# Projection stage: seven of the 32 batches multiplied as plain float32 instead of as a high and a low part

## The chip, the cores and the metric

The kernel runs on one core of a Trainium2 chip. The metric is the device time of one execution in microseconds (us); several executions of the same kernel are timed and their median is given. The engines are TensorE (PE in the profile; PEld is its weight load), VectorE (DVE), ScalarE (ACT), GpSimd (POOL) and SyncE (SP), which issues the DMA transfers here.

## The reference, cut to what matters

The input is 32 batches of 512 tokens with 256 features, float32. A state-space layer comes first and a quantised projection second. The projection needs the maximum over all batches (`gamma`) before its first product, so it is a stage of its own at the end.

```python
x = x + _L0_attn_ref(_layernorm(x), ...)          # first stage, all 32 batches
x = x + _L0_ffn_ref(_layernorm(x), weight, ln_gamma, ln_beta)

def _L0_ffn_ref(x, weight, ln_gamma, ln_beta):
    mu, var = jnp.mean(x, -1, keepdims=True), jnp.var(x, -1, keepdims=True)
    xn = (x - mu) * jax.lax.rsqrt(var + LN_EPS) * ln_gamma + ln_beta
    beta = jnp.mean(jnp.abs(weight))
    w_q = jnp.clip(ste_round(weight / (beta + EPS)), -1.0, 1.0)
    gamma = jnp.max(jnp.abs(xn))
    xq = jnp.clip(xn * QB / gamma, -QB + EPS, QB - EPS)
    y = jnp.einsum('bsd,du->bsu', xq, w_q)
    return y * (gamma * beta / QB)
```

## The kernel before

The first stage takes the 32 batches through the state-space layer, leaves the result of most of them in memory outside the core, and keeps a running maximum. The projection stage then goes over the 32 batches again, with batch `s` in one of 5 tiles `xc` (128 x 2 x 512), 4 pairs of split tiles, and 12 tiles for the rows that are loaded and stored. For one batch ScalarE normalises the rows, TensorE transposes them into PSUM, the tile `xc` is filled from PSUM (by VectorE, for 8 batches by ScalarE: `EVAC_ON_ACT`), VectorE clips it, ScalarE rounds it to a high part `q_hi`, GpSimd forms the low part `q_lo` by a subtraction, TensorE multiplies both parts by the quantised weight (values -1, 0, 1), and VectorE scales the product and adds the rows. Products of float32 data are otherwise made from such pairs throughout the kernel. Each engine works through its own fixed list: in step `s` VectorE clips batch `s`, finishes batch `s-2` and empties the transposes of batch `s+4`; ScalarE splits `s`, normalises `s+5` and, for its 8 batches, empties `s+4`; TensorE projects `s-1` and transposes `s+5`. Semaphores alone tie the lists together.

Of the kernel before, what the change touches and what calls it, by code (L numbers as in the profile page):

```python
# [24 lines left out]
F32 = mybir.dt.float32  # L25
# [29 lines left out]
def build(nc, x, w1T, w2T, w3T, dlT, AT, BT, CT, DT, ffn_w, columns, gamma_row, beta_row, out):  # L55
    B, L, D = x.shape
    H = dlT.shape[1]
    CD = D // P
# [11 lines left out]
    with ExitStack() as ctx:  # L70
        def sb(name, shape, dt=F32):
            return ctx.enter_context(nc.sbuf_tensor(name, shape, dt))
# [9 lines left out]
        wq = sb("wq", [P, CD, D], F32R)  # L82
# [70 lines left out]
        def rows(flat):  # L153
# [8 lines left out]
        xc = [xs, temps[:, 4 * TT * XW:].rearrange("p (r l) -> p r l", r=CD), z_buf, gate, s_buf]  # L162
        NV = len(xc)
# [38 lines left out]
        q_norm, q_T, q_evac_v, q_evac_a, q_clip, q_hi_s, q_lo_s, q_y, q_fin = (  # L202
            sem(n) for n in ("q_norm", "q_T", "q_evac_v", "q_evac_a", "q_clip", "q_hi", "q_lo", "q_y", "q_fin"))
# [4 lines left out]
        def wait(eng, s, value):  # L208

            if isinstance(value, int) and value <= 0:  # L210
                return
            eng.wait_ge(s, value)
# [42 lines left out]
            step(B + 3, 1)  # L255

        EVAC_ON_ACT = [2, 3] + list(range(7, B - 3, 4))

        def wait_evacuated(eng, s, c):

            if s < 0:
                return
            before = sum(e < s for e in EVAC_ON_ACT)
            if s in EVAC_ON_ACT:
                eng.wait_ge(q_evac_a, CD * before + c + 1)
# [8 lines left out]
        def outside(s):  # L274
            return not 0 <= s < B
# [99 lines left out]
        def _(pe):  # L375
# [174 lines left out]
            def projection(s):  # L550
                if outside(s):
                    return
                pe.wait_ge(q_lo_s, CD * s + CD)
                wait(pe, q_fin, 2 * (s - 1))
                for i in range(TT):
                    acc = y_bank(s, i // 2)[:, (i % 2) * D:(i % 2 + 1) * D]
                    tok = slice(i * P, (i + 1) * P)
                    for k in range(CD):
                        pe.matmul(acc, q_hi[s % NQ][:, k, tok], wq[:, k, :], start=(k == 0), stop=False)
                        done = pe.matmul(acc, q_lo[s % NQ][:, k, tok], wq[:, k, :], start=False, stop=(k == CD - 1))  # L560
                    if i % 2 == 1:
                        done.then_inc(q_y, 1)
# [17 lines left out]
        def _(act):  # L580
# [130 lines left out]
            def evacuate(s):  # L711

                if outside(s) or s not in EVAC_ON_ACT:
                    return
                for c in range(CD):
                    act.wait_ge(q_T, CD * s + c + 1)
                    if s >= NV:
                        act.wait_ge(q_lo_s, CD * (s - NV) + c + 1)
                    else:
                        act.wait_ge(v_z, CD * B)  # L720
                        act.wait_ge(g_zlo, CD * B)
                    act.activation(xc[s % NV][:, c, :], hb[:, 2 * (s % 2) + c, :], ACT.Identity, scale=col("ln_gamma", c),
                                   bias=col("ln_beta", c)).then_inc(q_evac_a, 1)

            def split_hi(s):
                if outside(s):
                    return
                wait(act, q_y, 2 * (s - NQ + 1))
                for c in range(CD):
                    act.wait_ge(q_clip, CD * s + c + 1)  # L730
                    act.activation(q_hi[s % NQ][:, c, :], xc[s % NV][:, c, :], ACT.Copy).then_inc(q_hi_s, 1)
# [71 lines left out]
        def _(dve):  # L803
# [278 lines left out]
            def evacuate(s):  # L1082

                if outside(s) or s in EVAC_ON_ACT:
                    return
                for c in range(CD):
                    dve.wait_ge(q_T, CD * s + c + 1)
                    if s >= NV:
                        dve.wait_ge(q_lo_s, CD * (s - NV) + c + 1)
                    elif s == 1:  # L1090
                        dve.wait_ge(g_hlo, HD * B)
                        dve.wait_ge(a_hhi, HD * B)
                    elif s == 4:
                        dve.wait_ge(p_mix, 2 * B)
                    dve.tensor_scalar(xc[s % NV][:, c, :], hb[:, 2 * (s % 2) + c, :], col("ln_gamma", c), col("ln_beta", c),  # L1095
                                      ALU.mult, ALU.add).then_inc(q_evac_v, 1)
# [54 lines left out]
        @block.gpsimd  # L1151
        def _(pool):
            chain = [0]

            def chained(ins):
                chain[0] += 1
                ins.then_inc(g_chain_0, 1)
                pool.wait_ge(g_chain_0, chain[0])

            chained(pool.memset(ident[:, :], 0.0))  # L1160
            chained(pool.memset(ones[:, :], 1.0))
            chained(pool.memset(neg_half[:, :], -0.5))
            pool.affine_select(out=ident[:, :], in_=ident[:, :], compare_op=ALU.not_equal, fill=1.0, base=0,
                               pattern=[[-1, P]], channel_multiplier=1).then_inc(g_const, 1)

            def x_norm_of(n):

                if absent(n):
                    return
                pool.wait_ge(v_xag, n + 1)  # L1170
                wait(pool, a_xn, n)
                hold(pool)
                pool.tensor_scalar(x_tmp[:, 0, :], x_mv[:, :, 1], LN_EPS, None, ALU.add).then_inc(g_xa, 1)
                pool.tensor_scalar(x_tmp[:, 1, :], x_mv[:, :, 0], -1.0, 0.0, ALU.mult, ALU.add).then_inc(g_xa, 1)
                pool.wait_ge(g_xa, 2 * n + 2)
                pool.tensor_tensor(x_norm[:, 0, :], x_tmp[:, 0, :], neg_half[:, :], ALU.pow).then_inc(g_xb, 1)
                pool.wait_ge(g_xb, n + 1)
                pool.tensor_tensor(x_norm[:, 1, :], x_tmp[:, 1, :], x_norm[:, 0, :], ALU.mult).then_inc(g_xnorm, 1)

            def x1_norm_of(n, r):  # L1180


                if absent(n):
                    return
                pool.wait_ge(v_x1ag, n + 1)
                hold(pool)
                pool.tensor_scalar(x1_tmp[:, 0, :], x1_mv[:, :, 1], 1.0 + FFN_LN_EPS, LN_EPS * FFN_LN_EPS,  # L1187
                                   ALU.mult, ALU.add).then_inc(g_x1a, 1)
                pool.tensor_scalar(x1_tmp[:, 1, :], x1_mv[:, :, 0], -1.0, 0.0, ALU.mult, ALU.add).then_inc(g_x1a, 1)
                pool.wait_ge(g_x1a, 2 * n + 2)  # L1190
                pool.tensor_tensor(x1[:, r, :, D], x1_tmp[:, 0, :], neg_half[:, :], ALU.pow).then_inc(g_x1b, 1)
                pool.wait_ge(g_x1b, n + 1)
                pool.tensor_tensor(x1[:, r, :, D + 1], x1_tmp[:, 1, :], x1[:, r, :, D], ALU.mult).then_inc(g_x1stat, 1)

            def hidden_lo(n, r, j):
                if absent(n):
                    return
                pool.wait_ge(a_hhi, HD * n + j + 1)
                if j == 0:
                    wait(pool, p_ssm, CD * (n - 1))  # L1200
                pool.tensor_tensor(h_lo[:, r, j, :], hsum[:, j % 2, :], h_hi[:, r, j, :].bitcast(F32),  # L1201
                                   ALU.subtract).then_inc(g_hlo, 1)

            def z_lo_of(n, m):
                if absent(n):
                    return
                pool.wait_ge(a_zhi, CD * n + m + 1)
                wait(pool, p_mix, 2 * n)
                pool.tensor_tensor(z_lo[:, m, :], z_buf[:, m, :], z_hi[:, m, :].bitcast(F32), ALU.subtract).then_inc(g_zlo, 1)  # L1209

            x_norm_of(0)

            def step(t, u):
                x_norm_of(t + 1)
                hidden_lo(t - 2, u, 3)
                x1_norm_of(t - 3, 1 - u)
                z_lo_of(t - 2, 0)
                z_lo_of(t - 2, 1)
                hidden_lo(t - 1, 1 - u, 0)
                hidden_lo(t - 1, 1 - u, 1)  # L1220
                hidden_lo(t - 1, 1 - u, 2)

            run_steps(step, pool)

            def split_lo(s):
                wait(pool, q_y, 2 * (s - NQ + 1))
                for c in range(CD):
                    pool.wait_ge(q_hi_s, CD * s + c + 1)
                    pool.tensor_tensor(q_lo[s % NQ][:, c, :], xc[s % NV][:, c, :], q_hi[s % NQ][:, c, :].bitcast(F32),
                                       ALU.subtract).then_inc(q_lo_s, 1)  # L1230

            for s in range(B):
                split_lo(s)
# [31 lines left out]
```

## Time and profile before

| what | before |
| --- | --- |
| time, median of 3 (lowest to highest) | 1298.86 us (1298.21 to 1299.09) |
| time of the profiled execution | 1298.69 us |
| span of the profiled execution | 1296.9 us |
| granted TensorE clock, mean over the span | 0.984 |
| busy share of the span: PE, DVE, ACT, POOL | 94%, 97%, 72%, 42% |
| DVE busy in each 10 us from 1180 to 1290 us | 10.00 us |
| PE busy in each 10 us from 1180 to 1280 us | 7.24 to 8.61 us |
| ACT busy in each 10 us from 1180 to 1270 us | 8.17 to 9.44 us |
| POOL busy in each 10 us from 1180 to 1290 us | 5.46 to 8.85 us |

The profile is one execution. "Busy" is time in which an engine had an instruction under way, also one that is held up after it has begun. The projection stage fills the last eighth of the span, about 1165 to 1297 us. A line number such as L1131 is that of the kernel before: L1131 is the clip, L1141 the scaling and adding at the end of a batch, L1095 the emptying of transposes on VectorE, L722 the same on ScalarE, L731 the high part, L1229 the low part, L547 the transposes, L559 and L560 the products of the high and the low part.

### The profile page before, as it was taken

Reading aid. Unit: us, or ns where it says so; the run is one execution under the profiler, and the core shown is the slowest. Engines: PE = TensorE matmul, PEld = TensorE weight load, DVE = VectorE, ACT = ScalarE, POOL = GpSimd, SP = SyncE. Lnnn points to the kernel's source line nnn. Section 1 sums busy time; section 2 is a strip of 40 time slices with the busy share of each in tenths; the row PEclk is TensorE's granted clock in tenths of the full one; section 3 lists DMA queues with packets and bytes.
Section 4 is the critical chain, followed back from the end, with each engine's and each line's share of the span. In section 5 each row is a group of like instructions: output and inputs, shape, how many; then the busy total and the mean of one; then the engine's idle time right before and its main releaser. Section 6 shows DMA issues by size and latency. Waiting matters only on the chain. (4 is left out here: it accounts for less than half of the span.)

```text
span 1296.9 us, 20059 instructions
## 1 busy us (share of the span) xinstructions
PE 1215.7 (94%) x6029; PEld 1012.5 (78%) x6029; DVE 1254.2 (97%) x2031; ACT 937.3 (72%) x1560; POOL 540.6 (42%) x520
## 2 busy tenths in 40 slices
PE   3899999999999999999999999999999999967776
PEld 2688888888888888888888888888888888757775
DVE  6989999999999999999999999999999999979998
ACT  5667777777777777777777777777777776657884
POOL 1234434434443444334433434444444433326666
PEclk8899999999999999999999999999999999988999
DMA  6212122222212222212112212212222111134884
GB/s 174 70 33 66 50 62 62 62 61 62 65 49 65 65 65 65 65 50 63 53 60 62 61 62 61 64 53 61 65 65 65 49 46 53 39 125 160 281 261 162
DMA packets 103718, 102.47 MB, mean 79 GB/s; under 512 B 12288, under 2 KB 95232, under 8 KB 103680
## 3 DMA queue, kind: packets, MB, share of 16 engines
q1 hardware_dynamic: 103680, 102.02, 26.0%
q8 instruction: 17, 0.28, 0.1%
q14 instruction: 21, 0.17, 0.0%
HBM read 53.09 MB, written 32.63 MB: 66 GB/s over the span
## 5 line engine op out<-in xcount | busy, mean ns | idle before, releaser
L1201 POOL TENSOR_TENSOR h_lo<-temps,h_hi 128x512 fp32r<-128x512 f32 x128 | 216.5, 1701 | 229.1 <-ACT h_hi L616 229.1
L1209 POOL TENSOR_TENSOR z_lo<-z_buf,z_hi 128x512 fp32r<-128x512 f32 x64 | 82.0, 1300 | 226.9 <-ACT z_hi L683 226.9
L896 DVE TENSOR_TENSOR_SCAN temps<-temps 128x512 f32<-128x512 f32 x128 | 165.7, 1295 | 0.1
L916 DVE TENSOR_TENSOR_SCAN temps<-temps 128x512 f32<-128x512 f32 x128 | 154.8, 1209 | 0.0
L608 ACT ACTIVATE temps<-temps 128x512 f32<-128x512 f32 x128 | 80.6, 630 | 62.3 <-DVE temps L896 59.4
L602 ACT ACTIVATE temps<-temps 128x512 f32<-128x512 f32 x128 | 77.0, 627 | 63.9 <-DVE temps L871 63.7
L384 PE MATMUL hidden_banks<-xs_hi,dl_hi 128*128 128x512 f32 x256 | 102.2, 399 | 12.6 <-DVE xs_lo L972 11.0
L1187 POOL TENSOR_SCALAR x_tmp<-x_mv 128x4 f32<-128x4 f32 x32 | 27.4, 856 | 201.0 <-DVE x_mv L1012 201.0
L450 PE MATMUL misc_banks<-h_hi,C_hi 128*128 128x512 f32 x256 | 103.5, 404 | 5.5 <-POOL h_lo L1201 5.5
L616 ACT ACTIVATE h_hi<-temps 128x512 fp32r<-128x512 f32 x128 | 77.0, 624 | 36.3 <-DVE temps L916 36.3
L386 PE MATMUL hidden_banks<-xs_hi,dl_lo 128*128 128x512 f32 x256 | 102.2, 399 | 0.0
L386 PE MATMUL hidden_banks<-xs_hi,A_lo 128*128 128x512 f32 x256 | 102.2, 399 | 0.0
L385 PE MATMUL hidden_banks<-xs_lo,dl_hi 128*128 128x512 f32 x256 | 102.1, 399 | 0.0
L385 PE MATMUL hidden_banks<-xs_lo,A_hi 128*128 128x512 f32 x256 | 102.0, 398 | 0.0
L452 PE MATMUL misc_banks<-h_hi,C_lo 128*128 128x512 f32 x256 | 101.5, 396 | 0.0
L384 PE MATMUL hidden_banks<-xs_hi,A_hi 128*128 128x512 f32 x256 | 101.5, 396 | 0.0
L451 PE MATMUL misc_banks<-h_lo,C_hi 128*128 128x512 f32 x256 | 101.3, 396 | 0.0
L386 PE MATMUL hidden_banks<-xs_hi,B_lo 128*128 128x512 f32 x256 | 101.0, 395 | 0.0
L385 PE MATMUL hidden_banks<-xs_lo,B_hi 128*128 128x512 f32 x256 | 100.7, 393 | 0.0
L384 PE MATMUL hidden_banks<-xs_hi,B_hi 128*128 128x512 f32 x256 | 100.0, 391 | 0.0
L908 DVE SCALAR_TENSOR_TENSOR temps<-hidden_banks,cols,temps 128x512 f32<-128x512 f32 x128 | 94.5, 738 | 1.3 <-issue 0.6
L888 DVE SCALAR_TENSOR_TENSOR temps<-hidden_banks,cols,temps 128x512 f32<-128x512 f32 x128 | 94.2, 736 | 0.0
(205 smaller groups left out, 3820.8 us busy)
## 6 DMA issues: line engine op xcount, KB each, us to landing
x_in<-x SPq DMA_DIRECT2D x128, 128.0 KB, 2.6
x_res<-x SPq DMA_DIRECT2D x32, 512.0 KB, 3.5
xn<-x_in SPq DMA_DIRECT2D x496, 32.0 KB, 1.9
x_scratch<-x SPq DMA_DIRECT2D x30, 516.0 KB, 2.7
temps<-x_scratch SPq DMA_DIRECT2D x12, 516.0 KB, 4.9
out<-temps SPq DMA_DIRECT2D x12, 512.0 KB, 4.0
out<-x SPq DMA_DIRECT2D x6, 512.0 KB, 3.2
runs<-x_scratch SPq DMA_DIRECT2D x4, 516.0 KB, 4.5
```

Source lines behind the costliest of these rows:

```text
L384: pe.matmul(bank, hi, x_hi[:, k, :], start=(k == 0), stop=False)
L385: pe.matmul(bank, hi, x_lo[:, k, :], start=False, stop=False)
L386: done = pe.matmul(bank, lo, x_hi[:, k, :], start=False, stop=(last and k == kt - 1))
L450: pe.matmul(mb[:, m, :], hi, h_hi[:, r, k, :], start=False, stop=False)
L451: pe.matmul(mb[:, m, :], hi, h_lo[:, r, k, :], start=False, stop=False)
L452: done = pe.matmul(mb[:, m, :], lo, h_hi[:, r, k, :], start=False, stop=(k == HD - 1))
L888: dve.scalar_tensor_tensor(out=delta[:, j % 2, :], in0=hb[:, 3 * (j % 2) + 1, :], scalar=col("A_b", j), in1=delta[:, j % 2, :], op0=ALU.ad ...
L896: dve.tensor_tensor_scan(out=cumul[:, j % 2, :], data0=delta[:, j % 2, :], data1=delta[:, j % 2, :], initial=0.0, op0=ALU.add, op1=ALU.byp ...
L908: dve.scalar_tensor_tensor(out=gated[:, j % 2, :], in0=hb[:, 3 * (j % 2) + 2, :], scalar=col("B_b", j), in1=cumul[:, j % 2, :], op0=ALU.ad ...
L916: dve.tensor_tensor_scan(out=hsum[:, j % 2, :], data0=gated[:, j % 2, :], data1=gated[:, j % 2, :], initial=0.0, op0=ALU.add, op1=ALU.bypa ...
L1201: pool.tensor_tensor(h_lo[:, r, j, :], hsum[:, j % 2, :], h_hi[:, r, j, :].bitcast(F32), ALU.subtract).then_inc(g_hlo, 1)
L1209: pool.tensor_tensor(z_lo[:, m, :], z_buf[:, m, :], z_hi[:, m, :].bitcast(F32), ALU.subtract).then_inc(g_zlo, 1)
```

## The change

The batches 3, 7, 11, 15, 19, 23 and 27 of the projection stage (`WHOLE`) have no high and low part. TensorE waits for their clip and multiplies the clipped tile itself, in float32, by the same weights read as float32: 8 products of 256 columns for such a batch instead of 16. ScalarE and GpSimd pass over these batches in their split, and a tile `xc` of such a batch is free once its product is done.

```diff
+        WHOLE = list(range(3, B - 3, 4))
+        def split_before(s):
+            return CD * (s - sum(e < s for e in WHOLE))
+        def wait_consumed(eng, s, c):
+            if s in WHOLE:
+                eng.wait_ge(q_y, 2 * s + 2)
+            else:
+                eng.wait_ge(q_lo_s, split_before(s) + c + 1)
...
             def projection(s):
...
-                pe.wait_ge(q_lo_s, CD * s + CD)
+                whole = s in WHOLE
+                if whole:
+                    pe.wait_ge(q_clip, CD * s + CD)
+                else:
+                    pe.wait_ge(q_lo_s, split_before(s) + CD)
                 wait(pe, q_fin, 2 * (s - 1))
...
                     for k in range(CD):
+                        if whole:
+                            done = pe.matmul(acc, xc[s % NV][:, k, tok], wq[:, k, :].bitcast(F32), start=(k == 0),
+                                             stop=(k == CD - 1))
+                            continue
                         pe.matmul(acc, q_hi[s % NQ][:, k, tok], wq[:, k, :], start=(k == 0), stop=False)
                         done = pe.matmul(acc, q_lo[s % NQ][:, k, tok], wq[:, k, :], start=False, stop=(k == CD - 1))
...
             def evacuate(s):          # on ScalarE, and the same on VectorE
...
                     if s >= NV:
-                        act.wait_ge(q_lo_s, CD * (s - NV) + c + 1)
+                        wait_consumed(act, s - NV, c)
...
             def split_hi(s):
-                if outside(s):
+                if outside(s) or s in WHOLE:
                     return
...
             def split_lo(s):
+                if s in WHOLE:
+                    return
                 wait(pool, q_y, 2 * (s - NQ + 1))
                 for c in range(CD):
-                    pool.wait_ge(q_hi_s, CD * s + c + 1)
+                    pool.wait_ge(q_hi_s, split_before(s) + c + 1)
```

## Rows read from the trace of the kernel before

**Rows 1.** Timeline of DVE, clips: start us, us, engine, line, operation, shape, count
```profile
1227.04 1.00 DVE L1131 TENSOR_SCALAR xs<-xs,scal 128x512 f32<-128x512 f32 x2
...
1229.28 2.16 DVE L1131 TENSOR_SCALAR temps<-temps,scal 128x512 f32<-128x512 f32 x2
...
1234.13 1.92 DVE L1131 TENSOR_SCALAR z_buf<-z_buf,scal 128x512 f32<-128x512 f32 x2
...
1244.65 2.17 DVE L1131 TENSOR_SCALAR xs<-xs,scal 128x512 f32<-128x512 f32 x2
```

**Rows 2.** Timeline of all engines around batch 15 (low part) and projection of 14
```profile
1227.17 1.09 PE L547 MATMUL hidden_banks<-ident,x_in 128*128 128x128 f32 x8 [0.70 <-ACT x_in L707]
...
1228.02 0.36 PE L559 MATMUL hidden_banks<-wq,s_hi 128*128 128x256 f32 x1
...
1228.45 2.71 POOL L1229 TENSOR_TENSOR z_lo<-xs,z_hi 128x512 fp32r<-128x512 f32 x2 [1.15 <-ACT z_hi L731]
...
1229.87 0.28 PE L560 MATMUL hidden_banks<-wq,s_lo 128*128 128x256 f32 x1
```

More of the change, by code:

```diff
@@ L1088, in evacuate @@
                     if s >= NV:
-                        dve.wait_ge(q_lo_s, CD * (s - NV) + c + 1)
+                        wait_consumed(dve, s - NV, c)
                     elif s == 1:
```

## The prediction

> The change acts in the projection stage, which VectorE bounds: it is busy without a gap from 1180 to 1290 us, so only a shorter VectorE list shortens the stage. The edit takes no instruction from VectorE. What it can take is a hold-up. A pair of clips takes 1.00 us for batch 15, but 2.16 us for batch 16 and 1.92 us for batch 17 [rows 1]. The clip of 16 begins at 1229.28, while GpSimd is forming the low part of batch 15 from 1228.45 to 1231.16, and ends just after it [rows 2]. I read this as VectorE held by GpSimd's subtraction. Every fourth step VectorE has no transposes to empty, so its next clip comes early and meets that subtraction: batches 4, 8, 12, 16, 20 and 24. The subtractions that go are those of 3, 7, 11, 15, 19 and 23 (27 is followed by a fast clip and gives nothing). The gain is 6 x (2.16 - 1.00) = 7.0 us [rows 1].
>
> The clip of the batch after (1.92) still meets the subtraction of its neighbour. ScalarE, rid of one split, starts that subtraction a little earlier, which may give back up to about 0.3 us in each of the six: some 1 us more.
>
> TensorE must not take VectorE's place. Four batches take 1244.65 - 1229.28 = 15.4 us now [rows 1], and would take 14.2 us. A batch costs TensorE 2.1 us of projection (1228.02 to 1230.15) and 1.1 us of transposes [rows 2], 12.8 us in four. That leaves 1.4 us, so a plain projection may last 3.5 us, 0.44 us for each of its 8 products, before TensorE bounds the stage. No row shows such a product; four times the spacing of the split ones (2.1 / 16 = 0.13 us, so 0.53 us, an estimate) would take 4.2 us and cost up to 0.7 us in each four batches at worst. I take off 0.5 us in all.
>
> The sum is 1298.9 - 7.0 - 1.0 + 0.5 = 1291.4 us. The strongest way to the other side: the plain products take 1 us or more each, TensorE then bounds the four batches at 12.8 - 2.1 + 8 = 18.7 us instead of 15.4, and the time ends near 1319 us.
>
> I predict 1291.4 us, with a range of 1288.0 to 1296.0 us; chances: 0.85 faster by over 0.2%, 0.08 within 0.2%, 0.07 slower.

## The result

The change makes the kernel slower.

| | before | after |
| --- | --- | --- |
| time, median (lowest to highest), 6 runs each | 1299.26 us (1298.21 to 1301.64) | 1308.11 us (1305.87 to 1308.90) |
| ratio, with its 95% interval | | 1.0065 (1.0052 to 1.0078) |
| span of the profiled execution | 1296.9 us | 1306.4 us |
| four batches of the projection stage | 15.37 us (all of it DVE busy) | 16.99 us (13.35 us DVE busy) |

The forecast was 1291.4 us (1288.0 to 1296.0 us). The kernel became 8.9 us slower instead. Line numbers of the kernel after are those of its own text: L1151 is the clip, L1161 the scaling and adding, L1115 the emptying of transposes on VectorE, L559 the transposes, L576 the plain float32 products, L579 and L580 the split products, L727 the normalisation, L751 the high part, L1251 the low part.

The head of the page after the change, busy time and instructions of each engine:

```profile
span 1306.4 us, 20019 instructions
PE 1227.2 (94%) x6029; PEld 1024.5 (78%) x6029; DVE 1241.6 (95%) x2031; ACT 929.5 (71%) x1546; POOL 521.4 (40%) x506
```

VectorE is busy for 12.6 us less than before (1254.2 us), and yet the span is 9.5 us longer. It has the same 2031 instructions. The timeline of VectorE after the change, over the steps that answer to [rows 1] (start us, us, engine, line, operation, shapes, count, and in brackets the idle time before it and its releaser):

```profile
1231.45 1.01 DVE L1151 TENSOR_SCALAR xs<-xs,scal 128x512 f32<-128x512 f32 x2
1232.38 1.40 DVE L1161 SCALAR_TENSOR_TENSOR xn<-misc_banks,scal,xn 128x512 f32<-128x512 f32 x2
1233.70 0.99 DVE L1151 TENSOR_SCALAR temps<-temps,scal 128x512 f32<-128x512 f32 x2
1234.61 1.40 DVE L1161 SCALAR_TENSOR_TENSOR temps<-hidden_banks,scal,temps 128x512 f32<-128x512 f32 x2
1239.66 1.53 DVE L1115 TENSOR_SCALAR xs<-hidden_banks,cols 128x512 f32<-128x512 f32 x2 [3.65 <-PE misc_banks L576]
1241.11 0.99 DVE L1151 TENSOR_SCALAR z_buf<-z_buf,scal 128x512 f32<-128x512 f32 x2
```

The clips of batch 16 (`temps`, 2.16 us before) and of batch 17 (`z_buf`, 1.92 us before) now take 0.99 us each. So the hold-up that [rows 1] show is gone in both, and the second clip gave up more than was forecast. But before VectorE fills the tile `xs` for batch 20, it stands idle for 3.65 us, until the last plain product (L576) of batch 15 is done. Batch 15 lies in `xs` too. Before the change VectorE never waited there.

The waits of VectorE from 1180 to 1300 us after the change (who waited for whom: us in all, times, longest):

```profile
DVE gate L1115 <- PE misc_banks L576: 6.3, 2, 3.3
DVE xs L1115 <- PE misc_banks L576: 3.6, 1, 3.6
DVE temps L1115 <- PE misc_banks L576: 3.6, 1, 3.6
DVE s_buf L1115 <- PE misc_banks L576: 3.6, 1, 3.6
DVE z_buf L1115 <- PE misc_banks L576: 3.6, 1, 3.6
```

These are six waits of 3.0 to 3.65 us, one for each four batches, 20.7 us in all. In the same stretch of the kernel before there are 1.2 us of waits, at the very end. The timeline of all engines after the change, around one such wait (which answers to [rows 2]):

```profile
1224.74 1.15 ACT L751 ACTIVATE xs_hi<-gate 128x512 fp32r<-128x512 f32 x2 [3.88 <-DVE gate L1151]
1225.80 2.06 ACT L727 ACTIVATE x_in<-x 128x256 f32<-128x256 f32 x4
...
1227.92 1.09 PE L559 MATMUL hidden_banks<-ident,x_in 128*128 128x128 f32 x8 [2.66 <-ACT x_in L727]
...
1231.94 1.39 PE L559 MATMUL hidden_banks<-ident,x_in 128*128 128x128 f32 x8
...
1235.06 1.04 PE L559 MATMUL hidden_banks<-ident,x_in 128*128 128x128 f32 x8
...
1235.93 3.62 PE L576 MATMUL misc_banks<-wq,xs 128*128 128x256 f32 x16
...
1239.39 1.04 PE L559 MATMUL hidden_banks<-ident,x_in 128*128 128x128 f32 x8
```

Here one sees the wait travel. VectorE's clip comes late, ScalarE has waited 3.88 us for it, TensorE waits 2.66 us for ScalarE's normalisation, and TensorE then works off two projections (of batches 13 and 14) and three sets of transposes before it comes to the plain projection of batch 15, on which VectorE waits again. The projection runs from 1235.93 to 1239.39, 3.46 us for 8 products (two records for each). Three stretches of this cycle, and then a whole one (stretch: its length, busy time of PE, PEld, DVE, ACT and POOL with the number of instructions, granted clock, DMA share, GB/s):

```profile
1225.00:1227.90 2.90, 0.26 (x3) 0.06 (x1) 2.90 (x6) 2.86 (x6) 2.38 (x2) 1.00 0.17 61
1227.90:1229.20 1.30, 1.28 (x11) 1.29 (x12) 1.30 (x3) 0.79 (x2) 0.12 (x2) 1.00 1.08 292
1229.20:1232.70 3.50, 3.50 (x19) 3.50 (x18) 3.50 (x7) 3.50 (x8) 2.52 (x2) 0.51 0.87 289
...
1239.66:1256.65 16.99, 14.33 (x98) 13.67 (x97) 13.35 (x22) 12.55 (x24) 7.54 (x6) 0.90 0.70 225
```

After the idle stretch TensorE is granted half its clock (0.51, the level of 1.2 GHz) for 3.5 us. This follows four of the six idle stretches of 2.61 to 2.66 us; behind the last two (2.65 and 2.66 us) the clock stayed at 1.00. In the whole cycle VectorE is busy for 13.35 of 16.99 us; the rest is the wait.

So there were two candidates for the loss. One is the tile that is now held up to the end of a long projection. The other is TensorE itself: the longer projection in its fixed order, and the half clock.

### The profile page after: what moved, and what is told of

Its sections match the earlier page's. It is cut to its first block and busy times, and to the rows that moved or that the text cites. A ratio compares the mean times of both kernels' runs of the same rounds, so it can differ in the third digit from the quotient of the medians.

```text
span 1306.4 us, 20019 instructions
## 1 busy us (share of the span) xinstructions
PE 1227.2 (94%) x6029; PEld 1024.5 (78%) x6029; DVE 1241.6 (95%) x2031; ACT 929.5 (71%) x1546; POOL 521.4 (40%) x506
```

## The experiments

Each was timed against the kernel before.

### A sixth tile

The sixth tile takes the place of one of the twelve row slots. From batch 8 on, each tile is used again after six batches. Both places that fill a tile now hand their own batch `s` to `wait_consumed`, and no longer `s - NV`.

```diff
-        R1 = 12
+        R1 = 11
+        sixth = x1n_row[:, 0:TT * D].rearrange("p (r l) -> p r l", r=CD)
+        ring = [sixth, xc[3], xc[4], xc[0], xc[1], xc[2]]
+        def xc_of(s):
+            return xc[s % NV] if s < 8 else ring[(s - 8) % 6]
...
         def wait_consumed(eng, s, c):
+            if s == 8:
+                return
+            s -= 5 if s < 8 else 6
```

> The changed kernel with a sixth tile for the clipped batches (taken from the twelve row slots, of which eleven are left), so that the tile of a plain batch is wanted again six steps later and not five. TensorE's work and its order stay: 8 plain float32 products in each of the seven batches. Theory (the tile is held): VectorE stands still 3.65 us in each cycle of four batches before it may fill the tile that batch 3, 7, 11, ... leaves, because the tile is now free only at the end of the plain projection; with a sixth tile these waits go, TensorE does not run dry either, and the cycle falls from 17.0 us to 13.5 to 14.5 us: 1289 to 1295 us. Rival (the plain projection is too long for TensorE's fixed order: 3.46 us against 1.97 us puts the next transposes late whatever the tiles do): the cycle stays at 16 to 17 us and the time at 1303 to 1308 us, with VectorE then waiting for the transposes. If eleven row slots were too few, waits for loads would show before ScalarE's normalisation.

Measured: 1288.47 us, ratio 0.9913 (0.9893 to 0.9933). The waits of VectorE from 1180 to 1300 us, and then one cycle of four batches from its windows:

```profile
DVE runs L1167 <- PE misc_banks L586: 1.2, 2, 1.0
DVE temps L1167 <- PE misc_banks L582: 0.2, 1, 0.2
```

```profile
1223.80:1237.47 13.67, 12.96 (x98) 12.18 (x97) 13.67 (x24) 12.56 (x25) 7.57 (x6) 1.00 0.95 306
```

TensorE does the same plain products in the same order as after the change (12.96 us busy in the cycle). But no wait for a tile is left, the clock stays at 1.00, and the cycle is 13.67 us, all of it VectorE's work. The time falls from 1308.11 to 1288.47 us. The rival, that TensorE's length and order set the cycle, falls. One part of the edit, eleven row slots in place of twelve, was not run by itself; VectorE stays fully busy with it, so it can only hide a cost, not make the gain.

### The hold alone

This is the kernel before, with all splits, in which the tile of the seven batches counts as free only after the projection.

```diff
         def wait_consumed(eng, s, c):
+            if s in WHOLE:
+                eng.wait_ge(q_y, 2 * s + 2)
+            else:
+                eng.wait_ge(q_lo_s, CD * s + c + 1)
```

> The kernel before, with all its splits and split products, and one thing of the change: the tile of batches 3, 7, ..., 27 counts as free only when the projection of the batch is done, not when its low part is. Theory (the tile is held): VectorE must wait about 1.1 us for the end of the projection before it fills the tile in each of six cycles, and gets back up to 0.9 us of it because the clip behind the wait no longer meets GpSimd's subtraction: 1299 to 1306 us, and waits of VectorE for TensorE's products appear at the filling of the tile, where the kernel before has none. Rival (length and order of TensorE's work): 1298 to 1300 us and no such waits.

Measured: 1302.39 us, ratio 1.0023 (1.0013 to 1.0033). The timeline of its VectorE at batches 16, 20 and 17 (L1139 is the clip, L1103 the filling of the tile):

```profile
1229.99 2.17 DVE L1139 TENSOR_SCALAR temps<-temps,scal 128x512 f32<-128x512 f32 x2
...
1234.65 1.53 DVE L1103 TENSOR_SCALAR xs<-hidden_banks,cols 128x512 f32<-128x512 f32 x2 [1.17 <-PE misc_banks L568]
1236.09 0.99 DVE L1139 TENSOR_SCALAR z_buf<-z_buf,scal 128x512 f32<-128x512 f32 x2
```

The wait appears with the hold alone, 1.17 us behind a split projection, where the plain one gave 3.65 us. The clip of batch 17 falls from 1.92 to 0.99 us though its neighbour's subtraction is still made: the late start takes it past the subtraction. The clip of batch 16 keeps its 2.17 us, as the subtraction of batch 15 is still there.

### TensorE kept busy in its idle stretch

```diff
             def transposes(s):
...
+                if s - 7 in WHOLE:
+                    for c in range(CD):
+                        wait_evacuated(pe, s - 2, c)
+                    for i in range(20):
+                        pe.transpose(hb[:, 2 * (s % 2), (i % TT) * P:(i % TT + 1) * P], ident[:, :], ident[:, :])
```

> The changed kernel with 20 extra transposes of the identity (their result is overwritten) in the place in every fourth step where TensorE stood idle for 2.66 us. Theory (the idle stretch is followed by a half clock: a granted clock of 0.51 from 1229.2 to 1232.7 in the changed kernel, in which a projection takes 3.2 instead of 2.0 us): the granted clock stays at 1.00 through the cycle, the cycle falls from 17.0 to about 15.5 us, and the time to 1298 to 1301 us. The waits of VectorE for the held tile stay, somewhat over 3 us each. Rival (the half clock does not lie on the path that sets the cycle, or comes whatever TensorE does in that stretch): 1306 to 1309 us.

Measured: 1305.74 us, ratio 1.0048 (1.0031 to 1.0065). The windows of its trace, then its timeline:

```profile
1225.00:1229.00 4.00, 3.58 (x33) 3.34 (x32) 4.00 (x8) 3.46 (x8) 2.85 (x3) 1.00 0.73 230
1229.20:1232.70 3.50, 2.75 (x24) 2.56 (x23) 3.50 (x7) 3.50 (x7) 1.16 (x1) 1.00 0.89 275
```

```profile
1223.81 2.34 PE L556 MATMUL hidden_banks<-ident 128*128 128x128 f32 x20
...
1230.24 1.09 PE L564 MATMUL hidden_banks<-ident,x_in 128*128 128x128 f32 x8 [0.74 <-ACT x_in L732]
...
1237.66 1.53 DVE L1120 TENSOR_SCALAR xs<-hidden_banks,cols 128x512 f32<-128x512 f32 x2 [3.00 <-PE misc_banks L581]
```

The half clock is gone, as expected, but the time lies a little below what the rival gave and far above what the theory gave. The cycle falls only from 16.99 to 16.35 us (1221.31 to 1237.66), where 15.5 us was expected. TensorE now gets through the next projection 1.4 us sooner with its transposes, and then waits 0.74 us for ScalarE, which had been hidden before. The fillers hold up nothing: the next transposes begin 5.26 us after VectorE fills the tile, as without them (5.25 us). So the half clock is a follow-up cost of 0.6 us in a cycle. The intervals of this kernel and of the changed one overlap, so the cycle says it, not the time. The changed kernel says the same without any filler: behind its fifth idle stretch the clock stayed at 1.00, and there the wait is 3.00 us and the cycle 16.34 us (1256.65 to 1272.99):

```profile
1256.65 1.53 DVE L1115 TENSOR_SCALAR s_buf<-hidden_banks,cols 128x512 f32<-128x512 f32 x2 [3.64 <-PE misc_banks L576]
...
1272.99 1.53 DVE L1115 TENSOR_SCALAR gate<-hidden_banks,cols 128x512 f32<-128x512 f32 x2 [3.00 <-PE misc_banks L576]
```

### Half of the plain products

The kernel leaves out the second half of the features in the sum of the seven batches.

```diff
                         if whole:
-                            done = pe.matmul(acc, xc[s % NV][:, k, tok], wq[:, k, :].bitcast(F32), start=(k == 0),
-                                             stop=(k == CD - 1))
+                            if k == 0:
+                                done = pe.matmul(acc, xc[s % NV][:, k, tok], wq[:, k, :].bitcast(F32), start=True, stop=True)
                             continue
```

> The changed kernel with five tiles and the held tile as it is, but only 4 of the 8 plain float32 products in each of the seven batches: the second half of the 256 features is left out of the sum there. The plain projection is then 1.73 us long instead of 3.46 us. Theory (what VectorE waits for is the end of the plain projection in the held tile, so the cost is the hold times the length): the wait at the filling of the tile falls from 3.65 us to about 1.2 us, the clips stay at 1.00 us, the cycle is about 13.3 + 1.2 = 14.5 us, and the time 1292 to 1297 us. Rival (the hold costs its turn in the order of the engines whatever the products last, by ScalarE's and TensorE's idle stretches that follow from it): the cycle stays above 15.4 us and the time above 1300 us.

Measured: 1295.21 us, ratio 0.9965 (0.9951 to 0.9979). Its timeline of VectorE at batches 16, 20 and 17:

```profile
1228.24 0.99 DVE L1151 TENSOR_SCALAR temps<-temps,scal 128x512 f32<-128x512 f32 x2
...
1231.83 1.53 DVE L1115 TENSOR_SCALAR xs<-hidden_banks,cols 128x512 f32<-128x512 f32 x2 [1.28 <-PE misc_banks L577]
1233.27 0.99 DVE L1151 TENSOR_SCALAR z_buf<-z_buf,scal 128x512 f32<-128x512 f32 x2
```

With the hold unchanged and the projection half as long, the wait falls from 3.65 to 1.28 us and the cycle to 14.61 us (1217.22 to 1231.83). Of the 2.37 us that the wait loses, 1.73 us is the length of the four products left out (0.43 us each). The rest, 0.64 us, is what the half clock costs by the run with the fillers, and here too the clock stays at 1.00 (from 1190 to 1275 us), as TensorE's idle stretch is down to 1.65 us. So the wait follows the length of what VectorE waits for.

## Why the prediction was wrong

**The main cause.** A batch that is multiplied whole keeps its clipped tile until its projection is done; a split batch gives it up when its low part is made. There are five tiles, so batch `s+5` needs the tile of batch `s`, and VectorE comes to fill it at the end of step `s+1`, when TensorE has only begun the projection of `s`. After the change VectorE stood still for 3.0 to 3.65 us before it could do so, once in every four batches (six waits, 20.7 us in all), where it had been busy without a gap. With a sixth tile, and the same plain float32 products in the same order, the kernel took 1288.47 us against 1308.11 us, and the waits were gone.

**The sum of a cycle of four batches.** VectorE was busy 15.37 us before and 13.35 us after, and waits 3.65 us: 17.0 us (measured: 16.99 us). The cycle is 1.62 us longer, and six of them would make 9.7 us, against 8.9 us measured (1308.11 - 1299.26); the last cycle, with a wait of 3.00 us, is only 16.34 us long.

**Right: what bounds the stage, and the clips.** The forecast had VectorE as the bound; with the sixth tile it is again busy without a gap, for all of the 13.67 us of a cycle. The forecast also said that the clips are held up by GpSimd's subtraction, and that without the low parts the clip of the following batch falls from 2.16 to 1.00 us. It fell to 0.99 us. The Trainium skill, "SBUF — State Buffer", section "SBUF: two separate sides", says that VectorE, for an operation in a mode that uses two ports, and GpSimd have one port pair in common, an exclusive lock held for the whole instruction, so that the other "fully blocks". The traces agree as far as they show it: with the subtraction under way a pair of clips, which read and write SBUF, took 2.16 us, without it 0.99 us. That the clips run in such a mode no view shows. The filling of a tile out of PSUM is not held up: it took 1.51 us before the change, from 1232.69 us, with a subtraction under way from 1232.80 to 1235.31 us.

**Mis-sized: the second clip.** The forecast gave the clip of the batch after (1.92 us) up to 0.3 us. It fell by 0.93 us, but not because of a lighter GpSimd: it starts so late behind the new wait that the subtraction is over. With only the hold added to the kernel before, this clip fell to 0.99 us as well. With the sixth tile, where there is no wait, it takes 1.39 us.

**The step that failed: the test that VectorE would stay busy without a gap.** The forecast let VectorE's four batches shrink from 15.4 to 14.2 us, on the condition that TensorE does not take VectorE's place. It weighed TensorE's work in four batches (12.8 us) against the 14.2 us, and found room for a projection of 3.5 us. The wait for the tile stood in the sum at nothing; it measured 3.65 us. The sizes on TensorE's side held. The plain products take 0.43 us each (3.46 us for 8), less than the estimate of 0.53 us, and with six tiles TensorE is busy 12.96 us in a cycle of 13.67 us, in which VectorE waits for nothing. The Trainium skill, "FP8 and Floating Point Precision", section "TensorE Precision Notes", gives true float32 four passes through the array; four times 256 columns at 2.4 GHz would be 0.427 us, an estimate by that page, and the trace agrees with 0.43 us. What the balance of engine times left out is when the data is let go. The diff changes the waits before the filling of a tile, from the end of the low part to the end of the projection, and the forecast priced the work removed and the work added, but not this wait. It could have been read from the trace before: the low part of batch 15 ends at 1231.16 us, VectorE begins to fill that tile at 1232.69 us, and even the split projection of batch 15 begins only at 1231.71 us and takes 2.1 us. So the tile was free 1.5 us before it was wanted, and the end of the projection, 1233.84, lies 1.15 us behind that moment; with the hold alone the wait measured 1.17 us.

**The strongest way to the other side was the wrong one.** The forecast saw a slower kernel only if a plain product took 1 us or more. The products took 0.43 us. The length does count, but through the held tile: with half of the plain products left out and the hold kept, the wait was 1.28 us in place of 3.65 us and the kernel took 1295.21 us; with the split products kept and only the hold added, the wait was 1.17 us and it took 1302.39 us. The 3.65 us come apart so: 1.17 us is the hold with a split projection; 1.49 us is the longer projection (3.46 us against 1.97 us); 0.65 us is the half clock (3.65 us with it, 3.00 us without); the 0.3 us that are left fit VectorE coming sooner, with its clip 1.2 us shorter, which no run shows by itself. The hold costs more than the clips give because the plain projection is long: with half of it the kernel was faster than before.

**A cost that follows from the wait.** While VectorE waits, ScalarE and TensorE run dry in turn, TensorE for 2.66 us, and behind four of the six such stretches it has a granted clock of 0.51 (1.2 GHz) for 3.5 us, just before it must reach the next plain projection. The Trainium skill, "TensorE: Matmul & The Clock Gate", Part 1, tells of such a gate with these two levels that follows how busy TensorE has been. The trace agrees on the levels, and in this stage the clock fell only behind idle stretches; why it stayed at 1.00 behind the last two, of 2.65 and 2.66 us, no run shows. With filler transposes in that stretch the clock stayed at 1.00, but the cycle fell only from 16.99 to 16.35 us, the length that the changed kernel's own last cycle has at a clock of 1.00. So the half clock makes up 0.6 us of a cycle that is 3.3 us longer than with six tiles.

**Where the gain was.** With the sixth tile the change gives 10.7 us (1299.17 to 1288.47 us), more than the 7.5 us forecast for it. The cycle is 13.67 us, where 14.2 us less up to 0.3 us was forecast: two of the four clip pairs were long before, and now one takes 0.99 us and the other 1.39 us.

## What to carry to other kernels

When a step between two engines is dropped and the consumer reads the earlier buffer itself, that buffer lives longer. Before weighing engine times, take from the trace the moment at which the bound engine next writes each buffer, and set it against the end of the new last reader; if the reader ends later, the ring needs one more buffer, or the gain turns into a wait. A wait that is put down to the last product of a batch, at an instruction that does not read that product, can be such a release of a buffer.

## What the runs showed of the hardware

- A plain float32 product of 128 x 128 by 256 columns takes 0.43 us, against 0.12 us from start to start for each of the two split products that it replaces: a projection of a batch holds TensorE for 3.46 us (1235.93 to 1239.39) against 1.97 us (1233.09 to 1235.06). A plain product has two records in the profile.
- TensorE's clock fell to 0.50 to 0.52 behind four of the six idle stretches of 2.61 to 2.66 us of the changed kernel, and stayed at 1.00 behind the two others. It stayed at 1.00 with idle stretches of 0.7 to 1.4 us in the kernel before, and of 0.73, 1.71 and, once, 2.33 us with half the plain products; there it fell to 0.50 behind one of 2.95 us near the end.
- Twenty identity transposes (2.34 us) in the idle stretch kept the clock at 1.00 and took 0.6 us off the cycle: TensorE was 1.4 us quicker and then waited 0.74 us for ScalarE.
- VectorE's clip from SBUF to SBUF took 2.16 us in place of 1.00 us under GpSimd's subtraction, and its filling of a tile out of PSUM kept its 1.51 us.
